# Constants made on GpSimd instead of loaded, in an 8-core attention and feed-forward kernel

**Profile.** One profiled execution on the slowest core, in us unless ns is written; L12 is line 12 of the kernel. 1 busy time (PEld: TensorE's weight loads), 2 busy tenths in 40 slices (PEclk: granted clock), 3 DMA queues, 4 the chain that ended last, 5 costly groups with the idle time before them and its releaser, 6 DMA issues.

```text
span 164.5 us, 3199 instructions; the slowest of 8 cores (161.6 to 164.5 us)
## 1 busy us (share of the span) xinstructions
PE 151.3 (92%) x1296; PEld 107.3 (65%) x1296; DVE 78.0 (47%) x273; ACT 47.7 (29%) x114; POOL 23.6 (14%) x41
## 2 busy tenths in 40 slices
PE   7599999999987898799878899999998999999992
PEld 5485897888955565675555596698887653343641
DVE  0508934200288794871887159943478121120212
ACT  3124773254420004124000111762382132211110
POOL 4235102200000000006000020400424600000000
PEclk9969999999999999999999999999999999999999
DMA  5899999999989999999999999999999744926001
GB/s 97 241 336 315 315 315 381 319 331 357 335 290 320 374 300 339 339 335 341 345 325 329 350 336 324 351 345 322 273 318 315 258 126 94 404 55 235 6 0 64
DMA packets 7678, 45.85 MB, mean 279 GB/s; under 512 B 1008, under 2 KB 3056, under 8 KB 4848
## 3 DMA queue, kind: packets, MB, share of 16 engines
q1 hardware_dynamic: 7376, 45.18, 83.1%
q10 hardware_dynamic: 288, 0.47, 1.3%
HBM read 45.39 MB, written 0.26 MB: 278 GB/s over the span
## 4 chain that ended last, share of the span: by engine, by line
PE 76%; DVE 16%; DMA 3%; issue 2%; ACT 1%; SPq 0%; DVEq 0%
PE ps L583 68%; DMA keep<-in_const 3%; DVE att L1152 3%; PE ps L675 3%; DVE keep L1166 2%; DVE keep L1169 2%; PE ps L595 1%; PE ps L958 1%; DVE keep L1277 1%; DVE att L1158 1%; DVE keep L1276 1%; DVE att L1149 1%; DVE keep L1314 1%; PE ps L700 1%; PE ps L927 1%
## 5 line engine op out<-in xcount | busy, mean ns | idle before, releaser
L583 PE MATMUL ps<-keep 128*128 128x256 bf16 (+6 forms) x293 | 42.8, 283 | 2.3 <-POOL keep L349 0.9
L583 PEld LDWEIGHTS ps<-keep 128*128 128x128 bf16 (+2 forms) x293 | 28.3, 109 | 10.6 <-issue 3.1
L583 PE MATMUL ps<-att 128*128 128x34 f32 (+5 forms) x128 | 19.7, 337 | 0.0
L583 PE MATMUL ps<-keep,first 128*128 128x256 f32 (+1 forms) x80 | 16.7, 370 | 0.0
L583 PEld LDWEIGHTS ps<-att 128*128 128x128 f32 (+3 forms) x128 | 14.5, 193 | 2.5 <-issue 0.4
L583 PE MATMUL ps<-att,keep 128*128 128x64 bf16 (+6 forms) x144 | 11.2, 219 | 4.7 <-DVE att L1152 3.5
L583 PEld LDWEIGHTS ps<-keep,first 128*128 128x128 f32 x80 | 14.4, 198 | 1.7
L583 PEld LDWEIGHTS ps<-att,keep 128*128 128x128 bf16 (+4 forms) x144 | 8.0, 113 | 11.0 <-DVE att L1152 7.9
L364 POOL TENSOR_TENSOR keep<-keep 128x1 f32<-128x1 f32 x8 | 4.5, 568 | 38.2 <-DVE keep L1006 38.2
L1305 DVE COPY keep<-ps 128x256 f32<-128x256 f32 x4 | 1.7, 424 | 16.4 <-PE ps L583 16.4
L508 ACT ACTIVATE ps<-ps 128x256 f32<-128x256 f32 x16 | 6.0, 372 | 7.8 <-PE ps L583 7.8
(11 more groups left out here) (187 smaller groups left out, 255.2 us busy)
## 6 DMA issues: line engine op xcount, KB each, us to landing
big<-in_piw SPq DMA_DIRECT2D x4, 2048.0 KB, 34.6
big<-in_ew SPq DMA_DIRECT2D x5, 1536.0 KB, 29.0
att<-in_ew SPq DMA_DIRECT2D x3, 1536.0 KB, 13.7
first<-in_ew SPq DMA_DIRECT2D x2, 1536.0 KB, 24.9
ffn<-in_ew SPq DMA_DIRECT2D x2, 1536.0 KB, 22.3
first<-in_ew SPq DMA_DIRECT2D x6, 512.0 KB, 6.2
second<-in_attn SPq DMA_DIRECT2D x1, 2052.0 KB, 21.1
first<-in_pat SPq DMA_DIRECT2D x1, 2048.0 KB, 14.9
```

The lines of the kernel that those rows point to most:

```text
L583: return pe.matmul(out, lhsT, rhs, start=start, stop=stop, skip_group_check=True)
```

**Timings so far.**

| what | value |
|---|---|
| time, median of 3 runs | 167.99 us (166.79 to 168.09) |
| the profiled execution: its time, and its span on the slowest core | 166.51 us, 164.5 us |
| spans of cores 0 to 7 | 161.8, 164.5, 162.6, 162.1, 161.8, 163.3, 164.1, 161.6 us |
| mean granted TensorE clock of cores 0 to 7 | 1.0, 0.99, 1.0, 1.0, 1.0, 0.998, 0.999, 1.0 |
| busy: PE, DVE, ACT, POOL (core 1) | 151.3, 78.0, 47.7, 23.6 us |

**Computes.**

```python
# x: 8 sequences of 256 tokens x 256; 16 heads of 16; 77 context rows
x = x + tanh(g_xattn[0]) * attention0(layernorm(x), ctx, ctx)        # softmax(-0.25 q k^T) v, then Wp
x = x + tanh(g_ffn[0])   * patterns(layernorm(x))                    # three top-k choices: 256, 128, 256
x = x + tanh(g_xattn[1]) * attention1(layernorm(x), ctx, ctx, mask)  # rotated q and k
x = x + tanh(g_ffn[1])   * experts(layernorm(x))                     # 16 experts of 32 tokens, one shared
return x
```

**Patch.** The identity, the ones and the triangle are no longer loaded: GpSimd makes them, the identity from ones by `affine_select` before the first tokens are normalised, the triangle after the first attention's biases. The tiled identity `rep` is copied from the identity by GpSimd. Head mask and gates (8 columns) travel at the head of the load with the context and the key weights. GpSimd's larger memsets move behind the first normalisation, and waits are moved to new semaphores. The table of constants is loaded in two parts instead of three.

```diff
-C_ID, C_HM, C_GATE, C_HM5, C_SUM, C_REP, C_ONE, C_TRI, C_DIG, C_STEP, C_IOTA, C_SEL, C_END = np.cumsum(
-    [0, P, HG // 2, 4, NCH * H, NCH * H, REP, P, P, DIGITS * LV, 2 * DIGITS * LV, CAP, 1]).tolist()
-
-KEY0 = ("WK", "BK", "BQ")
+C_ID, C_REP, C_ONE, C_TRI, C_HM, C_HM5, C_SUM, C_DIG, C_STEP, C_IOTA, C_SEL, C_END = np.cumsum(
+    [0, P, REP, P, P, HG // 2, NCH * H, NCH * H, DIGITS * LV, 2 * DIGITS * LV, CAP, 1]).tolist()
+
+KEY0 = ("HM", "GATE", "CTX", "WK", "BK", "BQ")
...
-PARTS_C = ((C_ID, C_HM5), (C_HM5, C_ONE), (C_ONE, C_END))
-WIDTH = dict(WK=2 * D, SK=2 * D, WQ=2 * D, SQ=2 * D, WV=2 * D, WP=2 * D, BV=D, BP=D, RA=S, RB=S, BK=2, BQ=2, SBK=2, SBQ=2)
+PARTS_C = ((C_HM, C_DIG), (C_DIG, C_END))
+WIDTH = dict(HM=HG // 2, GATE=4, CTX=DC * SK, WK=2 * D, SK=2 * D, WQ=2 * D, SQ=2 * D, WV=2 * D, WP=2 * D, BV=D, BP=D, RA=S, RB=S, BK=2, BQ=2, SBK=2, SBQ=2)
...
-        ident, onesf, tri = cst[:, C_ID:C_HM], cst[:, C_ONE:C_TRI], cst[:, C_TRI:C_DIG]
+        ident, onesf, tri = cst[:, C_ID:C_REP], cst[:, C_ONE:C_TRI], cst[:, C_TRI:C_HM]
...
-        sum5 = cst[:, C_SUM:C_REP].rearrange("p (c h) -> p c h", h=H)
+        sum5 = cst[:, C_SUM:C_DIG].rearrange("p (c h) -> p c h", h=H)
         rep = cst[:, C_REP:C_ONE]
-        hmask, iota, sel4, gates = (cst[:, C_HM:C_GATE], cst[:, C_IOTA:C_SEL], cst[:, C_SEL:C_END],
-                                    cst[:, C_GATE:C_HM5])
+        iota, sel4 = cst[:, C_IOTA:C_SEL], cst[:, C_SEL:C_END]
...
-        key0 = att(DC * SK + 2 * (GK + 1))
-        ctxT = key0[:, 0:DC * SK].rearrange("p (c n) -> p c n", c=DC)
-        prob = key0[:, DC * SK:].rearrange("p (u n) -> p u n", u=2)
+        key0 = att(AT[2]["WK"] + 2 * (GK + 1))
+        ctxT = key0[:, AT[2]["CTX"]:AT[2]["WK"]].rearrange("p (c n) -> p c n", c=DC)
+        prob = key0[:, AT[2]["WK"]:].rearrange("p (u n) -> p u n", u=2)
...
-        ident_in, key_in, const_in, rest_in, wq_in, attn_in, wp_in = sems(
-            "ident_in key_in const_in rest_in wq_in attn_in wp_in")
+        key_in, const_in, rest_in, wq_in, attn_in, wp_in = sems("key_in const_in rest_in wq_in attn_in wp_in")
+        ident_made, square_made, blanked = sems("ident_made square_made blanked")
...
@@ -289,13 +288,12 @@
         @block.sync
         def _(sp):
             sp.dma_start(x_sb[:, 0], x_rows[:, 0]).then_inc(x_in[0], 16)
-            sp.dma_start(cst[:, C_ID:C_HM5], const_ds[0]).then_inc(ident_in, 16)
             for (lo, hi), attn0_d, landed in zip(PARTS0, attn0_ds, (wq_in, attn_in, wp_in)):
                 span = slice(AT[0][lo], AT[0][hi])
                 if lo == "WP":
-                    sp.dma_start(cst[:, C_HM5:C_ONE], const_ds[1]).then_inc(const_in, 16)
+                    sp.dma_start(cst[:, C_HM:C_DIG], const_ds[0]).then_inc(const_in, 16)
                 sp.dma_start(att0[:, span], attn0_d).then_inc(landed, 16)
-            sp.dma_start(cst[:, C_ONE:C_END], const_ds[2]).then_inc(rest_in, 16)
+            sp.dma_start(cst[:, C_DIG:C_END], const_ds[1]).then_inc(rest_in, 16)
             sp.dma_start(pat, pat_d).then_inc(pat_in, 16)
             sp.dma_start(att1, attn1_d).then_inc(attn1_in, 16)
...
@@ -347,15 +345,14 @@
         @block.gpsimd
         def _(pool):
             pool.memset(one_b, 1.0).then_inc(cleared, 1)
-            pool.memset(ones_b, 1.0).then_inc(cleared, 1)
-            pool.memset(vblk, 0.0).then_inc(cleared, 1)
-            pool.memset(prob[:, :, GK:GK + 1], 1.0).then_inc(cleared, 1)
-            pool.memset(pvt[:, :, DV:DV + 1], 1.0).then_inc(cleared, 1)
             pool.memset(mhalf, -0.5).then_inc(cleared, 1)
             pool.memset(bn[:, :, 6:8], 0.0).then_inc(cleared, 1)
             pool.memset(bn[:, :, 8:9], D * EPS).then_inc(cleared, 1)
+            pool.memset(onesf, 1.0).then_inc(cleared, 1)
             pool.memset(ones_row, 1.0).then_inc(cleared, 1)
-            pool.wait_ge(cleared, 9)
+            pool.wait_ge(cleared, 6)
+            pool.affine_select(ident, onesf, pattern=[[-1, P]], compare_op=ALU.is_equal, fill=0.0, base=0,
+                               channel_multiplier=1).then_inc(ident_made, 1)
...
@@ -365,6 +362,7 @@
                                        ).then_inc(rstd_done, 1)
 
             def block_keys(layer):
+                hmask = key0[:, AT[2]["HM"]:AT[2]["GATE"]] if layer == 0 else cst[:, C_HM:C_HM5]
                 pool.wait_ge(kT_done, 2 * layer + 2)
                 for g in range(2):
                     pool.tensor_tensor(kbr[:, g], kT[:, g].unsqueeze(1).to_broadcast([P, HG // 2, SK]),
@@ -384,11 +382,16 @@
                 pool.tensor_tensor(xb, x_sb, bpt.unsqueeze(1).to_broadcast([P, NT, D]), ALU.add).then_inc(xb_done, 1)
 
             inv_std(0)
-            pool.wait_ge(ident_in, 16)
+            pool.memset(vblk, 0.0).then_inc(blanked, 1)
+            pool.memset(prob[:, :, GK:GK + 1], 1.0).then_inc(blanked, 1)
             block_keys(0)
+            pool.wait_ge(ident_made, 1)
+            pool.tensor_copy(rep[0:SK].rearrange("p (i k) -> p i k", i=3),
+                             ident[0:SK, 0:SK].unsqueeze(1).to_broadcast([SK, 3, SK])).then_inc(square_made, 1)
             pool.wait_ge(const_in, 16)
+            pool.wait_ge(blanked, 2)
             pool.tensor_tensor(vblk[:, :, :, HD], sum5, ones_row[:, 0:NCH * H].rearrange("p (c h) -> p c h", c=NCH),
-                               ALU.mult).then_inc(cleared, 1)
+                               ALU.mult).then_inc(blanked, 1)
             pool.wait_ge(tanh_done, 1)
...
@@ -396,6 +399,10 @@
             pool.wait_ge(sub_done, 1)
             scale_out(0)
             add_bias(0)
+            pool.memset(pvt[:, :, DV:DV + 1], 1.0).then_inc(square_made, 1)
+            pool.memset(ones_b, 1.0).then_inc(square_made, 1)
+            pool.affine_select(tri, onesf, pattern=[[1, P]], compare_op=ALU.is_ge, fill=0.0, base=0,
+                               channel_multiplier=-1).then_inc(square_made, 1)
             inv_std(1)
             pool.wait_ge(attn1_in, 16)
...
         @block.scalar
         def _(act):
             act.dma_start(x_sb[:, 1], x_rows[:, 1]).then_inc(x_in[1], 16)
-            act.dma_start(key0[:, 0:DC * SK + AT[2]["END"]], keys_d).then_inc(key_in, 16)
+            act.dma_start(key0[:, 0:AT[2]["END"]], keys_d).then_inc(key_in, 16)
...
@@ -493,8 +500,8 @@
                 copy_x(2 * layer + 1, PROJ_BANK)
 
             copy_xt(0)
-            act.wait_ge(ident_in, 16)
-            act.activation(tg, gates, ACT.Tanh).then_inc(tanh_done, 1)
+            act.wait_ge(key_in, 16)
+            act.activation(tg, key0[:, AT[2]["GATE"]:AT[2]["CTX"]], ACT.Tanh).then_inc(tanh_done, 1)
...
@@ -670,6 +677,8 @@
 
             def turn_weights(layer, u):
                 pe.wait_ge(exp_done, 4 * layer + u + 1)
+                if layer == 0 and u == 0:
+                    pe.wait_ge(blanked, 2)
                 for c5 in range(NCH):
...
@@ -680,7 +689,7 @@
                 g, t = unit(u)
                 pe.wait_ge(pt_done, 4 * layer + u + 1)
                 if u == 0:
-                    pe.wait_ge(cleared, 10)
+                    pe.wait_ge(blanked, 3)
                     pe.wait_ge(v_done, NCH * layer + NCH)
                 for c5 in V_ORDER:
...
@@ -715,7 +724,7 @@
                     values(0)
                 scores(layer, 1)
                 if layer == 0:
-                    pe.wait_ge(const_in, 16)
+                    pe.wait_ge(square_made, 1)
                     for c5 in V_ORDER:
                         chunk_values(0, c5)
...
@@ -763,7 +772,7 @@
 
             pe.wait_ge(cleared, 1)
             keep_clock(IDLE["start"], 0)
-            pe.wait_ge(ident_in, 16)
+            pe.wait_ge(ident_made, 1)
             transpose_xn(0)
             keep_clock(IDLE["keys"], 0)
...
@@ -1070,6 +1079,7 @@
                     bias_values(0)
                     shift_scores(0, 1)
                     dve.wait_ge(const_in, 16)
+                    dve.wait_ge(blanked, 1)
                     for c5 in V_ORDER:
                         spread_values(0, c5)
...
@@ -1108,7 +1118,7 @@
                 dve.tensor_tensor(q_sb[:, g, tokens], qa[:, turn], qb[:, turn], ALU.add
                                   ).then_inc(q_turned, 1)
 
-            dve.wait_ge(cleared, 9)
+            dve.wait_ge(cleared, 4)
             for t in range(NT):
...
@@ -1116,8 +1126,9 @@
             attend(0)
             normalise(1)
             dve.wait_ge(rest_in, 16)
+            dve.wait_ge(square_made, 4)
             dve.tensor_scalar(trim_b, tri, -1.0, None, ALU.add).then_inc(prepared, 1)
-            dve.wait_ge(ident_in, 16)
+            dve.wait_ge(ident_made, 1)
             dve.tensor_copy(ident_b, ident).then_inc(prepared, 1)
...
-    const[:, C_ID:C_HM] = np.eye(P)
-    const[:, C_ONE:C_TRI] = 1.0
-    const[:, C_TRI:C_DIG] = np.triu(np.ones((P, P)))
...
-    const[CHUNK[-1] - 1, C_SUM + H * (NCH - 1):C_REP] = TINY
-    const[0:SK, C_REP:C_ONE] = np.tile(np.eye(SK), 3)
```

(13 more changed lines are left out.)

**Outcome.** Change in run time: +1.1%.

| | before | changed |
|---|---|---|
| median of 20 runs each | 166.85 us (165.07 to 168.76) | 168.69 us (166.78 to 169.62) |
| ratio | | 1.0107, interval 1.0076 to 1.0137 |
| spans of cores 0 to 7, profiled execution | 161.8, 164.5, 162.6, 162.1, 161.8, 163.3, 164.1, 161.6 | 165.1, 162.7, 167.3, 163.0, 165.0, 163.9, 164.9, 166.4 |
| time of the profiled execution | 166.51 us | 169.04 us |

The changed kernel is slower by 1.1%.

A forecast was written before the change was run, and what follows sets the result against it. In the first 12 us TensorE was taken to bound the kernel, with the transfers behind it. Savings of 0.4 + 0.55 x 1.6 = 1.3 us gave a forecast of 166.6 us, range 165.0 to 168.2.

The forecast's parts named there:

- the transposes would end near 6.4 us: TensorE's start on core 1: without the identity's transfer, transposes start near 5.7 us instead of 6.92 and end near 6.4.
- the moved memsets at nothing: GpSimd's moved memsets lie off the chain and cost nothing, as the values need them only after 11 us.
- The case against the forecast: GpSimd's large memset sits beside VectorE's normalisation, keys land no earlier, clock falls: 168.6 us; slower by over 1% had 0.06.
- The expected case: The forecast itself: 0.4 us saved directly plus 0.55 x 1.6 us from the clock, 1.3 us in all, giving 166.6 us.
- the keys' load hardly changes, so keys start near 7.4 us: Keys' matmuls on core 1 wait for their load, which hardly shrinks, and start near 7.4 us instead of 7.79.
- the clock may hold, worth 0.55 x 1.6 us: Shorter TensorE gaps may hold the clock, giving 0.8 us on keys, about as much on queries; chance a little over half.
- the other constants and the copy of the tiled identity lie off the chain: The other 300 KB of constants not loaded and GpSimd's copy of the tiled identity do not affect the chain.
- The 0.4 us that the change was to save directly: At the keys' matmuls on core 1: starting near 7.4 us instead of 7.79 saves 0.4 us.

**Why the prediction was wrong.**

The main cause of the 1.1% is that the change opens gaps in TensorE's work before the keys in two ways, and that the granted clock then falls on many more cores. The two ways are a GpSimd memset that holds up VectorE's normalisation of the second tile, and a keys' load that lands 1.1 us later. Of the cores 7% before and 44% in the changed kernel had a mean clock below 0.992. In the changed kernel such a core took 165.5 us and one whose clock held 163.1 us (medians), and the time is that of the slowest of eight. The waits themselves are the smaller part: with the clock held, a core of the kernel before took 162.4 us. Undoing both ways brought the ratio to the kernel before, measured side by side, from 1.0174 (1.0115 to 1.0234) to 0.9986 (0.9920 to 1.0053); over all executions under 174 us it went from 1.011 to 1.002.

- **That the transposes would end near 6.4 us: wrong.** The wait for the identity did go. But the transposes of the second tile need VectorE's second normalisation, and GpSimd's 1.23 us memset, moved right behind its last work for the tokens, now runs across it. The two normalisations took 1.85 us instead of 0.93 on all eight cores. The forecast put the moved memsets at nothing, as lying off the chain, on the ground that the values need them only after 11 us. That is the step that failed first: nothing waits for the memset's result, but VectorE is held up while it runs. The case against the forecast did have it, with keys landing no earlier and the clock falling as before, at 168.6 us with a chance of 0.06 for slower by over 1%; 168.69 was measured. That the two agree is luck. The forecasts started from 167.99 us, the median of three executions of the kernel before, so 168.6 meant 0.6 us more (and the forecast of 166.6, from 167.99 - 1.3 = 166.7, 1.3 us less); over 20 executions that kernel takes 166.85 us, and 1.84 us more was measured, with the keys 1.1 us later and the clock down on more cores. The expected case should have had it, since the timeline before showed that the memset's new place is exactly when VectorE starts to normalise.
- **That the keys' load hardly changes, so keys start near 7.4 us: wrong.** It was said that the next weights take the place of the identity's 68 KB. They did more: the query weights (256 KB) are issued 0.47 us earlier, beside the keys, and the keys' load landed at 7.72 us instead of 6.59 (means of the eight cores). Putting an 82 KB load where the 68 KB one had been brought it to 6.53, though the same bytes were moved in all.
- **That the clock may hold, worth 0.55 x 1.6 us: wrong in sign.** The reasoning was right that TensorE's idle time bears on it. On the slowest core the clock fell to 0.5 of full speed, 1.2 GHz, and keys and queries took 1.99 and 3.70 us; a core at full clock takes 1.01 and 1.94, and the slowest core before, whose clock had fallen too, took 1.83 and 2.66. From keys to scores the fall cost 1.4 us on that core before (4.21 us against 2.81 on a core whose clock held), a little less than the 1.6 of the forecast, and 2.6 us on the slowest core of the changed kernel (5.42 against 2.81). But holding it was worked out for gaps of 0.8 and 0.5 us in place of one of 2.02 us, and on the slowest core there were gaps of 0.49, 0.94 and 0.65 us. With matmuls that compute nothing used put in the gaps and both waits left in, the queries took 1.94 us on all eight cores of the profiled execution. That execution and one more took 165.4 and 166.2 us, against a median of 167.9 us for the kernel before beside them; a third took 169.7 us, and four took 185 us with a pair of cores at a mean clock of 0.84. The Trainium skill, page "TensorE: Matmul & The Clock Gate", section "What's actually happening", says that the low level is the default and activity releases it; the trace agrees, in that the stretch after the gaps runs at 0.5 and the same core, kept busy, is granted 1.00 again from 16 us on.
- **That the other constants and the copy of the tiled identity lie off the chain: right but for a small piece.** The copy, the triangle and the constants not loaded show nowhere in the chain. Those were given as 300 KB beside the identity's 68 KB; the three parts of 504 KB shrank to two of 194.5 KB, which is 309.5 KB with the identity's 68 and 241.5 without. But with both causes undone the mean span of a core was still 162.95 us against 162.57, although the scores started no later (10.17 us in the mean against 10.23). Some 0.2 us of it sits in VectorE's first count of the first top-k search, where its idle time is 0.68 us instead of 0.25 + 0.23 in two places. What makes it was not tried.

Neither way alone is the cause. With the memset put back early the kernel was still 1.5% slower than before (interval 0.9 to 2.1%), as TensorE then waited for the keys' load, 1.29 us on the slowest core. With an 82 KB load put back ahead of the query weights it was 1.1% slower (0.6 to 1.6%), as the gap between the tiles stayed. Over all executions under 174 us these are 0.9% (0.4 to 1.3) and 0.5% (0.1 to 1.0). The intervals of the two overlap either way, so which is the larger part is open.

The 0.4 us that the change was to save directly did not show. With both causes undone the transposes no longer wait for the identity, yet the keys started at 7.01 us in the mean instead of 7.10 (two profiled executions, on two chips). On four of the eight cores TensorE then waited 0.19 to 0.85 us for the keys' load, which stood behind the identity.

**What to carry to other kernels.**

Before a transfer that TensorE waits for is removed, look what lands next and what is issued in its place: the order of issue on one queue sets when the load on the other lands. Work moved on GpSimd should be laid beside VectorE's timeline, since one memset can hold up the instruction that the chain hangs on. And near the start, a gap of about a microsecond costs more than its length where it lets the clock fall, above all where the slowest of eight cores is what is measured; close every gap there, as the kernel stayed slower than before with only one of two closed. Filling the gaps held the clock here, but its effect on the time rests on two executions out of seven.

**What the runs showed of the hardware.**

- A VectorE `tensor_scalar` of 128x256 f32 that starts 0.09 us after a GpSimd memset of 128x1360 f32 lasts 1.33 us instead of about 0.46, until 0.19 us after the memset's end.
- A load of 339 KB on one queue landed 1.1 us later in the mean, when 256 KB on the other queue were issued beside it and not 0.47 us behind it. With an 82 KB load put ahead of the 256 KB again, it landed as early as before (6.53 against 6.59 us).
- The clock falls core by core. In one execution of the changed kernel cores 1 and 3 kept it through gaps of 0.77 and 0.94 us, while cores 0 and 2 lost it after gaps of 0.94 us. How long the gap is does not decide it alone.
- The recorded mean clock can miss a fall: a core recorded at 1.000 ran its queries in 3.70 us, like a core granted 0.5, and not in 1.94.
- In ten executions of three kernels one or two pairs of cores ran at a mean clock of 0.83 to 0.85 and took about 20 us more, while the others of the chip kept 0.98 to 1.00.
